# Attention with a feed-forward layer on one core: row maxima split after an fp32 transpose, a lead of four steps, and the reciprocal on VectorE

### What is the reference?

```python
qkv = (x @ w_qkv.T + b_qkv).reshape(b, n, 3, H, D).transpose(2, 0, 3, 1, 4)
q, k, v = (qkv[0], qkv[1], qkv[2])
q = jax.nn.elu(q) + 1.0
k = jax.nn.elu(k) + 1.0
q = _apply_rope(q, sin, cos)
k = _apply_rope(k, sin, cos)
attn = jnp.einsum('bhnd,bhmd->bhnm', q, k) * scale
attn = jax.nn.softmax(attn, axis=-1)
attn_out = jnp.einsum('bhnm,bhmd->bhnd', attn, v)
...
lepe = jax.lax.conv_general_dilated(v_conv, w_lepe, window_strides=(1,), padding=((1, 1),), ...) + b_lepe[None, :, None]
return attn_out + lepe
...
h = jnp.concatenate([x, -x], axis=-1)
h = s0 * _conn_dense(k0, h)
h = jax.nn.relu(h) * 2
h = s1 * _conn_dense(k1, h)
h = jax.nn.relu(h) * 2
h = s2 * _conn_dense(k2, h)
...
x = _layernorm(x + _L0_attn_ref(x, w_qkv, b_qkv, w_lepe, b_lepe), axis=-1)
x = _layernorm(x + _L0_ffn_ref(x, k0, k1, k2, s0, s1, s2), axis=-1)
```

### What was edited?

- GpSimd's `split_max` is gone. TensorE transposes the fp32 maxima themselves as soon as the last of them is read off, and VectorE makes the two fp16 parts out of the transpose in PSUM, with two dependent operations (`split_max_rows`) where it had one copy. The transpose stands at the same place as before, at `kt` = 5 of a pair.
- `LEAD` goes from 6 to 4, so the start stage has 12 steps of maxima where it had 14, and the last batch has scores with queries in rows in two steps more.
- In the start stage TensorE computes both halves of one head and then those of the other, where it alternated between the heads.
- VectorE takes the reciprocal of the softmax sums (`reciprocal_o`), at `kt` = 3 of a pair; GpSimd keeps the product.
- `lepe` has its own temporary instead of two rows of `work`, so ScalarE no longer waits for it, and its seven operations are dealt out over the pairs as 2, 2, 2 and 1 where it had 3, 3 and 1. In the first batch the preparation of q and k is dealt out over more pairs.
- The layer norm's statistics and normalisations move to other steps; the eight normalisations of a half no longer stand in eight successive steps.
- In the start stage VectorE rotates k (GpSimd did), and ScalarE makes the high parts of q and k.
- SyncE issues a freed stack's loads one pair later, behind that pair's maxima rows.

The diff, without declarations of buffers and semaphores:

```diff
@@ -40,7 +40,7 @@
 KF = F // P
 PAIRS = H // 2
 RING = 4
-LEAD = 6
+LEAD = 4
 PARTS = 2
 ROWS = P // 2
 STACK = 3 * D
@@ -53,16 +53,15 @@
 HI_PER_BATCH = 2 + 4 * T // 2
 ELU_OPS, ROTATE_OPS, SPLIT_OPS = 4, 6, 6
 SIDE_OPS = ELU_OPS + ROTATE_OPS + SPLIT_OPS
-MAX_OPS = 3
-START_OPS = (8, 10, 12, 14)
+START_OPS = (7, 8, 15, 16)
 SCALE_OPS = (2, 5)
 LEPE_OPS = 7
 MAX_LOAD = 16 * 2 * PARTS
 LN_OPS = 2 * T
-STATS_STEPS = ((9, 10, 11, 12, 13, 14, 15, 16), (None, None, None, None, 35, 36, 37, 38))
-NORMALISE_STEPS = (2 * T + 6, 6 * T + 1)
+STATS_STEPS = ((7, 8, 9, 10, 11, 12, 13, 14), (None, None, None, None, 32, 33, 34, 35))
+NORMALISE_STEPS = ((17, 20, 21, 23, 25, 28, 29, 31), (37, 38, 39, 41, 44, 46, 47, 49))
 LOAD = 16 * 8
 PROJ = ("qA", "qB", "kA", "kB")
...
@@ -444,13 +440,29 @@
                     for p in range(PARTS):
                         row = h * ROWS + STACK + p
                         sp.dma_start(q_stack[row:row + 1, (j + 1) % RING].rearrange("o (t q) -> o t q", q=P),
-                                     max_rows[(p * 2 + h) * T:(p * 2 + h + 1) * T, :]).then_inc(max_loaded, 16)
+                                     max_rows[h * T:(h + 1) * T, p, :]).then_inc(max_loaded, 16)
             def load_edges(kind, b):
                 units.wait_read(sp, kind, b, ("V", 1))
                 sp.dma_start(v_ext[1:P, 0, :], v_ext[0:P - 1, T, :]).then_inc(edges_loaded, 16)
                 sp.dma_start(v_ext[0:P - 1, T + 1, :], v_ext[1:P, 1, :]).then_inc(edges_loaded, 16)
+
+            def load_freed_stack(kind, b, j):
+
+                if j < 0:
+                    if kind != "first":
+                        units.wait_full(sp, "first" if b == 1 else "mid", b - 1, ("T", PAIRS - 1, T - 1, 0, 1))
+                        load_stacks(b, j + RING)
+                    return
+                if kind == "last" and j + RING >= PAIRS:
+                    return
+                units.wait_full(sp, kind, b, ("T", j, T - 1, 0, 1))
+                if j + RING < PAIRS:
+                    load_stacks(b, j + RING)
+                else:
+                    sp.wait_ge(scratch_written, b * 64 + 64)
+                    load_stacks(b + 1, j + RING - PAIRS)
             def store_out(m):
                 sp.wait_ge(ln_done, (m * 2 + 2) * T)
@@ -503,14 +515,7 @@
                         load_max(kind, b, j)
                     if j == PAIRS - 1 and kind != "first":
                         store_out(b - 1)
-                    if kind == "last" and j + RING >= PAIRS:
-                        continue
-                    units.wait_full(sp, kind, b, ("T", j, T - 1, 0, 1))
-                    if j + RING < PAIRS:
-                        load_stacks(b, j + RING)
-                    else:
-                        sp.wait_ge(scratch_written, b * 64 + 64)
-                        load_stacks(b + 1, j + RING - PAIRS)
+                    load_freed_stack(kind, b, j - 1)
             written_out(iteration)
             store_out(NB - 1)
@@ -549,19 +554,17 @@
             def start_scores(v):
-                pair = [("S", -1, v, h) for h in range(2)]
                 for h in range(2):
-                    units.wait_free(pe, "start", 0, pair[h])
-                for half in range(2):
-                    for h in range(2):
-                        last = score_half(("start", pair[h]), v // T, v % T, h, half)
-                        if half == 1:
-                            last.then_inc(units.full_sem(pair[h]), 1)
+                    unit = ("S", -1, v, h)
+                    units.wait_free(pe, "start", 0, unit)
+                    for half in range(2):
+                        last = score_half(("start", unit), v // T, v % T, h, half)
+                    last.then_inc(units.full_sem(unit), 1)
             def head_bounds(kind, b, w):
                 unit = ("scale", w)
-                pe.wait_ge(dve_setup, 4)
+                pe.wait_ge(dve_setup, 3)
                 units.wait_read(pe, kind, b, ("proj", 2 * w + 1))
                 units.wait_free(pe, kind, b, unit)
                 bank = units.half(kind, unit, 0)
@@ -604,10 +607,9 @@
             def max_rows_T(kind, b, j):
                 unit = ("max rows", j)
-                pe.wait_ge(max_split, (b * PAIRS + j + 2) * MAX_OPS)
+                units.wait_read(pe, kind, b, ("S", j, T - 1 - LEAD if j >= 0 else T - 1, 1))
                 units.wait_free(pe, kind, b, unit)
-                nc.tensor.transpose(units.half(kind, unit, 0).bitcast(F16)[0:PARTS * 2 * T, 0:P],
-                                    max_parts[:].rearrange("q p t -> q (p t)"), ident16[:])\
+                nc.tensor.transpose(units.half(kind, unit, 0)[0:2 * T, 0:P], maxima[:, (j + 1) % 2], ident[:])\
                   .then_inc(units.full_sem(unit), 1)
             def o_rows(kind, b, j):
...
@@ -800,8 +802,6 @@
                 unit = ("proj", ct)
                 units.wait_full(act, kind, b, unit)
-                if ct == 0 and kind != "start":
-                    act.wait_ge(lepe_done, b * LEPE_OPS + LEPE_OPS)
                 if ct % 2 == 0 and kind == "first":
                     act.wait_ge(start_split, START_OPS[-1])
                 elif ct % 2 == 0 and kind == "mid":
@@ -854,6 +854,13 @@
             act.wait_ge(bias_loaded, 16)
             stage_b("start", 0, {})
+            for which, w in enumerate((work[:], work_of("start", 1))):
+                act.wait_ge(scale_made, SCALE_OPS[which])
+                for c, (src, dst) in enumerate(((w[:, 3], parts[:]), (w[:, 1], parts_b))):
+                    act.wait_ge(start_split, 8 * which + 3 + 3 * c)
+                    if which == 1:
+                        act.wait_ge(start_written[c], 16)
+                    nc.scalar.activation(dst[:, 0], src, ACT.Copy, scale=in_scale[:, which:which + 1]).then_inc(start_hi, 1)
             act.wait_ge(pool_setup, 4)
             units.wait_read(act, "start", 0, ("V", 1))
             for j in range(RING):
@@ -887,9 +894,9 @@
                         elif kt == 3 and j not in (0, PAIRS // 2):
                             next_v(kind, b, j - 1)
-                        for which, start in enumerate(NORMALISE_STEPS):
-                            if kind != "first" and 0 <= j * T + kt - start < T:
-                                normalise(b * 2 - 2, which, j * T + kt - start)
+                        for which in range(2):
+                            if kind != "first" and j * T + kt in NORMALISE_STEPS[which]:
+                                normalise(b * 2 - 2, which, NORMALISE_STEPS[which].index(j * T + kt))
             written_out(iteration)
             copy_o("end", NB, -1)
@@ -902,18 +909,28 @@
         @block.vector
         def _(dve):
-            def row_max(kind, b, unit, parity, t, h, split_before=0):
-                wait(dve, max_split, split_before)
+            def row_max(kind, b, unit, parity, t, h):
                 units.wait_full(dve, kind, b, unit)
                 nc.vector.reduce_max(maxima[:, parity, h * T + t:h * T + t + 1], units.both(kind, unit), AXIS_XY)\
                   .then_inc(units.free_sem(unit), 1)
-            def copy_max_rows(kind, b, j):
+            def reciprocal_o(kind, b, j):
+
+                n = b * PAIRS + j
+                units.wait_read(dve, kind, b, ("O rows", j))
+                wait(dve, attn_written, n)
+                o = o_rows_sb[:, n % 2].rearrange("p (g c) -> p g c", c=32)
+                nc.vector.reciprocal(rden[:], o[:, :, D]).then_inc(reciprocal_done, 1)
+
+            def split_max_rows(kind, b, j):
                 unit = ("max rows", j)
                 units.wait_full(dve, kind, b, unit)
                 wait(dve, max_loaded, b * (PAIRS * MAX_LOAD) + (j + 1) * MAX_LOAD)
-                nc.vector.tensor_copy(max_rows[:], units.half(kind, unit, 0).bitcast(F16)[0:PARTS * 2 * T, 0:P])\
+                m = units.half(kind, unit, 0)[0:2 * T, 0:P]
+                nc.vector.tensor_scalar(max_rows[:, 0], m, -1.0 / MAX_ONES, None, ALU.mult).then_inc(max_split, 1)
+                dve.wait_ge(max_split, b * PAIRS + (j + 2))
+                nc.vector.scalar_tensor_tensor(max_rows[:, 1], m, -1.0 / MAX_ONES, max_rows[:, 0], ALU.mult, ALU.subtract)\
                   .then_inc(units.free_sem(unit), 1)
             def elu(kind, b, unit):
@@ -1002,20 +1019,16 @@
                 if t == T - 1:
                     for i in range(T):
                         if i == 0:
-                            wait_apart(dve, ln_stats, (m2 + which) * LN_OPS + T, (dve_setup, 4))
+                            wait_apart(dve, ln_stats, (m2 + which) * LN_OPS + T, (dve_setup, 3))
                         nc.vector.bn_aggr(moments[:, i, :], stats[:, i, :]).then_inc(ln_stats, 1)
-            def split_start(which, src, dst, i):
-
-                n = START_OPS[i] - 2
+            def low_start(which, w):
+
                 scale = in_scale[:, which:which + 1]
-                if i >= 2:
-                    dve.wait_ge(start_written[i % 2], 16)
```

(125 more changed lines are left out.)

### What does the profiler show before the change?

The page is one execution under the profiler, slowest core; times in us unless marked ns, Lnnn a source line. Parts: engine busy times, 40 slices in busy tenths (PEclk is TensorE's granted clock), DMA queues, the critical chain, the costliest instruction groups (busy, mean ns, idle before and its releaser), DMA issues.

```text
span 2401.3 us, 41722 instructions
## 1 busy us (share of the span) xinstructions
PE 2161.6 (90%) x16960; PEld 839.9 (35%) x16960; DVE 1524.1 (63%) x1629; ACT 1428.8 (59%) x2601; POOL 1144.7 (48%) x726
## 2 busy tenths in 40 slices
PE   4397798999999999999989999999999999899977
PEld 2021222452225422354224622354223542244234
DVE  6766598329972499527983299725994279844432
ACT  1066597428883398625974198733986269833921
POOL 4519527662457527473276625475284733700200
PEclk8588899999999999999999999999999999899988
DMA  5001101001100101001110011001110011000000
GB/s 166 24 8 32 54 22 39 15 12 54 56 21 18 40 23 55 14 18 48 48 30 16 19 45 56 21 18 43 37 38 14 18 52 58 16 8 1 19 1 18
DMA packets 40272, 77.81 MB, mean 32 GB/s; under 512 B 15008, under 2 KB 19472, under 8 KB 36880
## 3 DMA queue, kind: packets, MB, share of 16 engines
q1 hardware_dynamic: 34896, 52.07, 7.6%
q0 software_dynamic: 5184, 23.07, 2.7%
HBM read 47.32 MB, written 25.17 MB: 30 GB/s over the span
## 4 chain that ended last, share of the span: by engine, by line
PE 55%; DVE 14%; POOL 14%; ACT 10%; issue 4%; DMA 3%; SPq 0%; ACTq 0%; POOLq 0%; DVEq 0%
PE unit_banks L670 23%; DVE maxima L908 11%; PE o_bank L592 9%; PE unit_banks L524 8%; ACT probs L762 8%; PE unit_banks L681 5%; PE unit_banks L629 4%; POOL work L1257 2%; POOL rden L1239 2%; PE unit_banks L641 2%; POOL base L1259 2%; DMA base<-in_x 1%; POOL base L1254 1%; POOL hres L1267 1%; PE unit_banks L534 1%
## 5 line engine op out<-in xcount | busy, mean ns | idle before, releaser
L908 DVE TENSOR_REDUCE maxima<-unit_banks 128x1 f32<-128x1024 f32 x1024 | 1190.3, 1213 | 134.3 <-PE unit_banks L524 129.6
L762 ACT ACTIVATE probs<-unit_banks 128x512 f32<-128x512 f32 x2048 | 1090.1, 607 | 298.7 <-PE unit_banks L534 286.5
L524 PE MATMUL unit_banks<-k_stack,q_stack 48*128 48x512 f16 x2048 | 637.0, 401 | 105.1 <-DVE maxima L908 63.4
L534 PE MATMUL unit_banks<-q_stack,k_stack 50*128 50x512 f16 x2048 | 666.2, 397 | 34.5 <-ACT probs L762 28.4
L592 PE MATMUL o_bank<-probs,v_pair 128*32 128x256 f32 x8192 | 667.3, 405 | 0.4 <-ACT probs L762 0.4
L670 PE MATMUL unit_banks<-h0T,w 128*128 128x512 f16 x2048 | 444.7, 379 | 0.0
L960 DVE SCALAR_TENSOR_TENSOR h1T<-unit_banks,h1T 128x1024 f16<-128x1024 f32 x64 | 78.4, 1224 | 414.8 <-ACT h1T L836 414.8
L1227 POOL TENSOR_TENSOR max_scaled<-maxima,ln_consts 128x16 f32<-128x16 f32 x63 | 14.6, 232 | 637.1 <-DVE maxima L908 619.9
L592 PEld LDWEIGHTS o_bank<-probs,v_pair 128*32 128x32 f32 x8192 | 171.6, 110 | 387.6 <-ACT probs L762 235.2
L524 PEld LDWEIGHTS unit_banks<-k_stack,q_stack 48*128 48x128 f16 x2048 | 117.5, 95 | 525.2 <-DVE maxima L908 279.3
L836 ACT ACTIVATE h1T<-unit_banks 128x1024 f16<-128x1024 f32 x64 | 65.5, 1023 | 388.3 <-PE unit_banks L670 388.3
(11 more groups left out here) (127 smaller groups left out, 1572.3 us busy)
## 6 DMA issues: line engine op xcount, KB each, us to landing
xT_sb<-in_xT SPq DMA_DIRECT2D x9, 1024.0 KB, 16.0
base<-in_x POOLq DMA_DIRECT2D x8, 1024.0 KB, 5.9
q_stack<-q_scratch SPq DMA_DIRECT2D x128, 64.0 KB, 2.0
k_stack<-k_scratch SPq DMA_DIRECT2D x128, 64.0 KB, 2.0
out<-hres SPq DMA_DIRECT2D x8, 1024.0 KB, 4.1
q_scratch<-parts POOLq DMA_DIRECT2D x14, 512.0 KB, 3.3
k_scratch<-parts POOLq DMA_DIRECT2D x14, 512.0 KB, 5.8
q_stack<-q_scratch SPq DMA_DIRECT2D x128, 32.0 KB, 1.9
```

The costliest lines, as they stand in the source:

```text
L524: return nc.tensor.matmul(units.half(unit[0], unit[1], half), q_stack[row:row + STACK, r, t * P:(t + 1) * P], k_stack[row:row + STACK, r, ...
L534: nc.tensor.matmul(units.half(kind, unit, 0), k_stack[row:end, r, kt * P:(kt + 1) * P], q_stack[row:end, r, half * 512:(half + 1) * 512], ...
L762: nc.scalar.activation(probs[:, 2 * (kt % 2) + h, half * 512:(half + 1) * 512], units.half(kind, unit, 0), ACT.Exp, scale=exp_regs[2 * j + ...
L908: nc.vector.reduce_max(maxima[:, parity, h * T + t:h * T + t + 1], units.both(kind, unit), AXIS_XY)\
```

### What were the times without the change?

| quantity | value |
|---|---|
| time, median of 3 runs | 2399.99 us (2399.28 to 2402.57) |
| the profiled execution: its own time, and its span | 2403.18 us, 2401.3 us |
| mean granted TensorE clock of it | 0.948 |
| busy: TensorE matmuls | 2161.6 us, 90% of the span |
| busy: VectorE | 1524.1 us, 63% |
| busy: ScalarE | 1428.8 us, 59% |
| busy: GpSimd | 1144.7 us, 48% |
| chain that ended last, by engine | TensorE 55%, VectorE 14%, GpSimd 14%, ScalarE 10%, issue 4%, DMA 3% |

### Did it help?

Faster: a run takes 2.8% less time than it did.

The changed kernel takes 2333.26 us (median of 4 runs, 2329.82 to 2338.44) where the kernel before takes 2400.51 us: a ratio of 0.9721, 95% interval 0.9701 to 0.9741, or 67 us less. The profiled execution has a span of 2332.8 us.

What follows compares the result with a forecast made beforehand. Attention steps were taken as bound by TensorE, VectorE and ScalarE at once, with GpSimd's queue holding back the maxima after batch changes. 22 + 30 + 28 - 16 - 4 = 60 us saved, so 2340 us, between 2305 and 2378 us.

Steps and rivals of the forecast that it cites:

- The start stage: Before the first pair: scores hidden and first split off the chain, net of the last batch's extra scores, saves 22 us.
- The reasoning on the scores: Start stage: one head behind the other hides scores beneath VectorE's maxima; fourteen steps took 50 us, twelve take 29.
- TensorE's waits for the split: Mostly first batch: all 39.7 us of waiting for GpSimd's split maxima goes, some returns as other waits; 30 us gained.
- The forecast return for the later preparation of k: First batch: preparing k later may hold up the stacks of the next batch, costing 4 us.
- The batch changes: After seven batch changes: smoother GpSimd, spread normalisations and a clock nearer 1 give 4 us each, 28 us.
- What VectorE pays: Attention pairs: second split operation and reciprocal cost some 0.5 us for each of 64, 32 us, about half exposed: 16 us.
- The strongest way to a slower end: VectorE exposes all 32 us and waits before each reciprocal: 22 us gained, 96 lost, some 2474 us; slower had chance 0.05.

### Why was the prediction right in its sum, and where its terms were not?

**The main cause.** In the kernel before, TensorE's transpose of the row maxima waited for GpSimd, which had convolution or preparation of the next batch queued in front of its small split: 39.7 us of direct waits, and slow pairs behind them. The changed kernel has no such wait. Moving the split to VectorE alone, in the kernel before, took 37 us off (2365.18 us), more than half of the 67 us gained. TensorE's waits for ScalarE's exponentials fell as well, from 28.4 us before to 15.7 with the split moved alone and 9.4 in the changed kernel; no run separates them from the holds. The dealing out of the convolution and of the norms' steps is worth about 17 us more: with the old dealing in the changed kernel it took 2350.59 us. The 13 us that remain belong to all the rest together: the start stage, the shorter lead, the first batch's order, the reciprocal, the convolution's own temporary and the later loads of the stacks. No run splits them cleanly, and the parts need not add up.

**There were two cures for one ailment.** The prediction credited the gain to taking the split out of GpSimd's hands. That does cure the hold, but so does the dealing out, at least together with the rest of the change: with the split left on GpSimd and all the rest changed, the kernel took 2293.22 us, 40 us less than the changed kernel, and TensorE waited 4.6 us for the split. With the old dealing as well it took 2376.98 us, with 36.6 us of these waits. So the dealing is worth 84 us under GpSimd's split (some 12 of them perhaps a low clock in the last pair) and 17 us under VectorE's, and the split's move is worth 37 us alone and minus 40 us beside the rest. Whether the dealing out would do alone, without the reciprocal's move, was not tested. I had not asked which cure the second would make redundant.

**The start stage: 22 us forecast, 9.9 us there at the end of the first pair.** The reasoning on the scores was right: they went beneath the maxima, twelve steps took 29.7 us (58.5 to 88.2) where fourteen had taken 53.7 us with the split (60.4 to 114.1), and the maxima ended 25.9 us sooner. What failed is the step from there to the end. The change also put GpSimd's first convolution (81 to 115 us) beside VectorE's setup of the weights. Two operations of one element per partition with two SBUF inputs then took 3.8 and 4.3 us, not 0.16. Each ended with GpSimd's operation of the moment: at 94.86 and 99.43 us, where GpSimd's ended at 94.84 and 99.41. Larger ones took 4.2 and 4.9 us, not 2.3 and 0.75. With the convolution held until the weights were done, these durations were back at the small values, the first pair ended 18.6 us sooner and the kernel took 2311.81 us. The Trainium skill, "GPSIMD Engine Reference", § 1 "Specifications", says that GpSimd shares its SBUF interfaces with VectorE, with contention for VectorE's instructions that have two SBUF inputs or run in a 2-port mode. By that rule the two-input operations of the setup should be held when GpSimd is in an operation, and at 3.8 and 4.3 us two of the small ones are; the other two, of 0.16 us, started within 0.05 us of the end of a GpSimd operation. The sign was in the trace of the kernel before: its 4.35 us for a split operation of 16 elements per partition ended, at 94.12 us, with GpSimd's product of the moment, at 94.09, and I used the row without asking why it was so long:

```profile
89.77 4.35 DVE L1064 TENSOR_TENSOR max_parts<-max_scaled,max_parts 128x16 f16<-128x16 f32 x1
89.58 4.51 POOL L1259 TENSOR_TENSOR base<-base,work 128x2048 f32<-128x2048 f32 x1
```

**TensorE's waits for the split: 30 us forecast net of returns, about 29 us measured** between the end of the first pair and that of pair 4 of batch 0, where 26.8 of the 39.7 us lay, in three waits behind the preparation of q and k. The forecast return for the later preparation of k was too small: 4 us forecast, 11 us measured before the end of batch 0, with one wait of 8.1 us for the stacks of the next batch.

**The batch changes: 28 us forecast, 42 us measured, and this is net of what VectorE pays there and of a loss that I did not see.** In seven batches TensorE waited about 2.4 us for the maxima rows, because the 1 MB load of the input was issued by GpSimd among the pieces of those rows, and in the 15 us around six of the seven waits the granted clock was 0.88 to 0.93. With that load merely started 1.9 us later the kernel took 2306.64 us, 27 us less, without these waits and at a clock of 1.00 there. Without the meeting the batches would have given nearly 70 us. The kernel before had the meeting too, with the load 1.9 us after the first piece and seven waits of 12.3 us in all. Without the reciprocal and the split on GpSimd the load comes 0.7 us after the first piece, and the seven waits are 17 us. The Trainium skill, "DMA: Bandwidth & Descriptors", § "Issuing engines are not separate DMA queues", says that transfers started by different engines run on the same 16 DMA engines and interleave; the rows that came late beside GpSimd's load agree.

**What VectorE pays: 16 us forecast, at most about 18 us by the runs.** The split's two operations take 0.27 and 0.28 us where one copy took 0.20, and the reciprocal 0.24 us, together 0.6 us for a pair or 38 us in all. With the reciprocal back on GpSimd the kernel took 2328.66 us, 5 us less, which is near the noise; between the kernel with the later load (2306.64 us) and that with the split left on GpSimd (2293.22 us) lie another 13 us, pairs of 19.3 against 18.9 us. These 13 us are not shown to be VectorE's alone: TensorE's transpose of the fp32 maxima takes 0.28 us where that of the fp16 parts took 0.22, 4 us in 64 pairs. So up to half of the busy time showed, which fits the forecast without proving it.

**The strongest way to a slower end**, all of VectorE's work exposed and its reciprocal held up for each pair, did not happen. The pairs of the later batches from the third on, other than the long one with stage b in it, stayed between 18.6 and 20.9 us.

The sum, 60 us against 67 (2340 us forecast, 2333.26 us measured), is closer than its terms, and in that it was lucky. By the ends of the pairs, which are net of what VectorE pays, the start gave 10 us of 22, the first batch 18 of 26 (30 less the return of 4), and the seven others 42, where 28 less most of VectorE's 16 us had been forecast. So the first two came out 20 us short, and the batch changes made up for it with nearly 30 us more than forecast, although 27 were lost there. The three make 70 us; 1.5 us go back behind the last pair, and the rest is the scatter of single runs.

### What carries over to other kernels?

When a tuned kernel has a small operation held up in a queue behind large ones, there are two cures, to move the small one and to break up the large ones; test each alone, as the second one applied may cost more than it brings (here 40 us, of which 27 came from a transfer that then started earlier). When an engine off the critical path becomes faster, look at the transfer that it issues next: a megabyte issued in the 2.65 us in which another engine issues four pieces of 2 KB each that TensorE is waiting for cost 27 us in seven meetings, and 1.9 us of idle work avoided them. And ask of every row that looks too long for its size what ran beside it: the change may move that meeting to a busier place.

### What did the runs show of the hardware that was not expected?

- A VectorE operation on one element per partition with two SBUF inputs took 3.77 and 4.34 us while GpSimd ran products of 4.5 us, and 0.16 us while GpSimd stood still. Operations with one input between them kept to 0.15 to 0.17 us in the same stretch, though the first of the setup, with one input of three elements, took 2.14 us; which one-input operations are held was not settled. The maxima, read from PSUM, took 1.2 us either way.
- In the same stretch GpSimd was slowed too: one of its products of 128x2048 took 6.42 us beside VectorE's large two-input operation, where the products before it took 4.5 us.
- A load of 1 MB issued 0.68 us after the first of four small pieces made TensorE wait 2.1 to 2.7 us for them, and one issued 1.9 us after it, in the kernel before, 1.3 to 2.7 us; issued as the last piece was, 2.6 us after the first, it cost nothing. In one such case the granted clock was 0.88 in the 14.8 us around the wait, and 1.00 in the same stretch without it.
